# Row means of the layer-2 contexts from two more weight columns, squares on ScalarE

## The chip, the cores and the metric

One Trainium2 chip, all eight cores, each core running the same program on two of the sixteen graphs; no core talks to another. The metric is device microseconds of the slowest core. TensorE multiplies (it writes PSUM banks), VectorE and ScalarE read the banks and work on SBUF, GpSimd works on SBUF only, and SyncE issues the DMAs. Each engine takes its instructions in order; they meet at semaphores.

## The reference

x has 16 graphs of 512 nodes with 384 features; adj is a 512x512 matrix per graph. The first block is a 12-head attention masked by adj, added to x and layer-normed. The second block, two layers of a graph network, is what matters here:

```python
for l in range(L):                                   # L = 2
    m_left, m_right = h @ W_left[l].T, h @ W_right[l].T
    u = triangles of (h @ m_left.T) and (h @ m_right.T), over sqrt(384)
    e = exp(u) * adj
    attention = e / (sum(e, axis=2) + 1e-10)
    ctx = attention @ (h @ W_lin[l].T + b_lin[l])
    mu, sigma = mean(ctx), std(ctx, ddof=1)          # per row
    h = relu((ctx - mu) / (sigma + 1e-3) * ln_a[l] + ln_b[l])
out = layernorm(x1 + h)                              # x1: output of the first block
```

## The kernel before, in words

Everything is in blocks of 128 nodes (NT = 4 tiles per graph) and 128 features (DC = 3 chunks). Every fp32 product is made of three passes over a high and a low part of each operand. After 96 attention tiles (to about 180 us) come four *slots* k: slots 0 and 1 are layer 1 of graphs 0 and 1, slots 2 and 3 are layer 2 of the same graphs. A slot consists of features (h transposed), six sides (m_left and m_right), four value tiles, four rows of scores, four rows of exponentials and four context tiles. TensorE's order for slot k is: contexts of slot k-1, values of k, two score rows, features of k+1, two score rows, sides of k+1; slot 3 ends with its values and contexts. The order on every engine is written out by hand.

A value tile has 384 columns; beside them in SBUF lie two more, a one and a zero, so a context tile (matmul of 386 columns, line 709) brings its row's sum of e in column 384. The normalisation of a context is not divided by that sum: the kernel adds EPS_LN times the sum to the deviation instead (`denominator`, line 1187).

In layer 2 each context tile n of slot 2 goes through `context_centered` (line 1203) on VectorE: bn_stats over the bank, denominator, bn_aggr, then `z = (ctx - mean) * a_row`, which frees the bank (`c_read`). TensorE's context n waits for `c_read` of tile n-2. GpSimd takes the root of the variance (`deviation`, line 1494), VectorE makes the factor and applies it (`scale_context`, line 1222), in pairs of tiles in slot 2 and tile by tile in slot 3. In slot 3, tile 0 goes that way too, and tiles 1, 2 and 3 (ACT_STATS) have their sum, mean and squares made by ScalarE (`context_moments`, line 881): an Identity with accumulation, a 128x1 scaling, a Square with accumulation. Behind that `residual` adds x1, and the final layernorm takes its moments from ScalarE (`closing_squares`, tiles 0 and 1) or VectorE (`closing_moments`, tiles 2 and 3).

At the end of slot 1, VectorE's queue holds in this order: the last `side_lo` (line 1134), memsets of `pick_parts` (lines 1396 and 1399), the low part of the bias (`b_parts`, line 1401), then slot 1's contexts (`context_out`, line 1175), whose line 1180 frees the bank. Over the same stretch GpSimd runs `corners` (line 1484), four TENSOR_TENSOR of 128x384 in SBUF. ScalarE copies the high parts of the sides (line 858) and made the high part of the bias much earlier (line 973). At the end of the slot 2 loop pass VectorE runs `residual_and_shift` (line 1259) and three memsets (`ones_beside`).

Of the kernel before, what the change touches and what calls it, by code (L numbers as in the profile page):

```python
# [28 lines left out]
P = 128  # L29
# [32 lines left out]
ACT_STATS = (1, 2, 3)  # L62
ACT_SQUARES = (0, 1)
# [15 lines left out]
def build(nc, ctx, x, xT, adj, adjT, Wq, bq, Wk, bk, Wv, bv, beta, WT_left, WT_right, WT_lin, b_lin, ln_a, ln_b,  # L79
# [13 lines left out]
    def over(*generations):  # L93
# [8 lines left out]
        if rest:  # L102
# [22 lines left out]
    c_sum, c_mean_neg, c_square = (sb(name, [P, NT]) for name in ("c_sum", "c_mean_neg", "c_square"))  # L125
# [10 lines left out]
    w_names = [(f"weights{n}", [P, 2, DC, D], F32R) for n in range(3)]  # L136
# [23 lines left out]
                      + [(name, [P, D]) for name in ("b_row0", "b_row1", "a_row", "lb_row")]  # L160
                      + [("b_parts", [P, D], F32R), ("pick_parts", [P, P], F32R)])
# [71 lines left out]
    c_summed, c_mean, c_squared = sem("c_summed"), sem("c_mean"), sem("c_squared")  # L233
# [121 lines left out]
    def _(sp):  # L355
# [75 lines left out]
        for dst, src in ((b_row[0], b_lin[0]), (b_row[1], b_lin[1]), (a_row, ln_a[1]), (lb_row, ln_b[1])):  # L431
            sp.dma_start(dst[:, :], src.partition_broadcast(P)).then_inc(rows_loaded, 16)
# [15 lines left out]
    def _(pe):  # L448
# [201 lines left out]
        def value(k, n):  # L650
            r = VAL + n
            w, split = layer_weight(layer(k), 2)
            if n == 0:
                pe.wait_ge(wl_lo, split)
            if k == SLOTS - 1 and n >= 2:
                pe.wait_ge(c_read, k * NT)
            else:
                pe.wait_ge(p_lo, k * OUTS + r - 1)
            if k == 0 and n == 3:
                pe.wait_ge(normed, GROUPS)  # L660
            n_mm = 0
            for s, t in PASSES:
                for h in range(DC):
                    n_mm += 1
                    last = nc.tensor.matmul(value_bank(k, n)[:, 0:D], hT[k % 2][:, s, h, n * P:(n + 1) * P],  # L665
                                            w[:, t, h, :], start=(n_mm == 1), stop=(n_mm == 9 and layer(k) == 0))
            if layer(k):
                pe.wait_ge(b_lo, 1)
                last = nc.tensor.matmul(value_bank(k, n)[:, 0:D], pick_parts[:, :], b_parts[:, :],
                                        start=False, stop=True)  # L670
            last.then_inc(p_done, 1)
# [118 lines left out]
    def _(act):  # L790
# [46 lines left out]
        def layer_weight_hi(n):  # L837
            act.wait_ge(wl_staged[n % 2], (n // 2 + 1) * 16)
            nc.scalar.copy(weights[n % 3][:, 0, :, :], stages[n % 2]).then_inc(wl_hi, 1)  # L839
# [20 lines left out]
        def value_hi(k, n):  # L860
            act.wait_ge(p_done, k * OUTS + VAL + n + 1)
            nc.scalar.copy(slot_vals(k)[:, 0, n, 0:D], value_bank(k, n)[:, 0:D]).then_inc(p_hi, 1)  # L862
# [18 lines left out]
        def context_moments(n):  # L881

            src = context_bank(SLOTS - 1, n)
            done = ACT_STATS.index(n) + 1
            act.wait_ge(c_done, (SLOTS - 1) * NT + n + 1)
            wait(act, c_squared, done - 1)
            nc.scalar.activation(h_f[n % 2][:, 0:D], src[:, 0:D], ACT.Identity, accum_out=c_sum[:, n:n + 1]).then_inc(c_summed, 1)
            act.wait_ge(c_summed, done)
            nc.scalar.activation(c_mean_neg[:, n:n + 1], c_sum[:, n:n + 1], ACT.Copy, scale=-1.0 / D).then_inc(c_mean, 1)
            act.wait_ge(c_mean, done)  # L890
            nc.scalar.activation(h_f[n % 2][:, 0:D], src[:, 0:D], ACT.Square, bias=c_mean_neg[:, n:n + 1],
                                 accum_out=c_square[:, n:n + 1]).then_inc(c_squared, 1)

        def closing_squares(n):

            act.wait_ge(res_done, n + 1)
            nc.scalar.activation(r_mean_neg[:, n:n + 1], r_sum[:, n:n + 1], ACT.Copy, scale=-1.0 / D).then_inc(r_mean, 1)
            act.wait_ge(r_mean, n + 1)
            nc.scalar.activation(stage1[:, 1 + n, :], y[1][:, n, :], ACT.Square, bias=r_mean_neg[:, n:n + 1],
                                 accum_out=r_square[:, n:n + 1]).then_inc(r_squared, 1)  # L900
# [115 lines left out]
    def _(dve):  # L1016
# [120 lines left out]
        def value_lo(k, n):  # L1137
            to = slot_vals(k)
            dve.wait_ge(p_hi, k * OUTS + VAL + n + 1)
            nc.vector.tensor_tensor(to[:, 1, n, 0:D], value_bank(k, n)[:, 0:D], to[:, 0, n, 0:D].bitcast(F32),  # L1140
# [62 lines left out]
        def context_centered(k, n):  # L1203
# [3 lines left out]
            if k == SLOTS - 1 and n in ACT_STATS:  # L1207
                dve.wait_ge(c_squared, ACT_STATS.index(n) + 1)
                denominator(k, n)
                nc.vector.scalar_tensor_tensor(z[:, n, :], src[:, 0:D], c_mean_neg[:, n:n + 1], a_row[:, :], ALU.add,  # L1210
                                               ALU.mult).then_inc(c_read, 1)
                return
# [4 lines left out]
            if k == SLOTS - 1:  # L1217
                dve.wait_ge(res_pool, NT)
            nc.vector.scalar_tensor_tensor(z[:, n, :], src[:, 0:D], mv1[:, n, 0:1], a_row[:, :], ALU.subtract,  # L1219
                                           ALU.mult).then_inc(c_read, 1)  # L1220

        def scale_context(k, i):
# [5 lines left out]
            by_act = k == SLOTS - 1 and tiles[0] in ACT_STATS  # L1228
            nc.vector.scalar_tensor_tensor(dens[:, cols], std[:, cols], (D - 1.0) ** -0.5 if by_act else STD_SAMPLE,
# [129 lines left out]
        for k in range(SLOTS - 1):  # L1359
# [45 lines left out]
        dve.wait_ge(p_done, k * OUTS + VAL)  # L1405
        ones_beside(vals_last)
# [32 lines left out]
    def _(pool):  # L1439
# [25 lines left out]
        def layer_weight_lo(n):  # L1465
            w = weights[n % 3]
            pool.wait_ge(wl_hi, n + 1)
            nc.gpsimd.tensor_tensor(w[:, 1, :, :], stages[n % 2], w[:, 0, :, :].bitcast(F32),  # L1468
# [25 lines left out]
        def deviation(k, i):  # L1494
# [4 lines left out]
            if k == SLOTS - 1 and tiles[0] in ACT_STATS:  # L1499
                pool.wait_ge(c_squared, ACT_STATS.index(tiles[0]) + 1)  # L1500
# [133 lines left out]
```

## Time and profile before

| | us |
|---|---|
| median of 3 runs | 331.61 (331.04 to 332.23) |
| the profiled execution's own time | 330.19 |
| its span, slowest core (core 7) | 328.5 |
| spans of the eight cores | 326.6 to 328.5 |
| granted TensorE clock, mean of each core | 0.987 to 0.989 |
| TensorE busy | 300.5 (91%) |
| VectorE busy | 244.0 (74%) |
| ScalarE busy | 190.6 (58%) |
| GpSimd busy | 108.4 (33%) |

The page of the profile gives these shares first, then the chain of work that ended last, followed back from the last instruction; the waits list who stood for whom; the timeline of one engine lists its instructions in order, with the idle time in front of one in brackets and who ended it. The span runs from the first to the last instruction, and 1.7 us of the execution lie around it.

### The profile page before, as it was taken

How to read it: one execution, taken by the hardware profiler on the slowest of the kernel's cores; microseconds unless marked ns; L12 is line 12 of the kernel's file. 1: busy time of each engine (PE TensorE's matmuls, PEld its weight loads, DVE VectorE, ACT ScalarE, POOL GpSimd, SP SyncE). 2: the span in 40 equal slices, each digit the busy share in tenths (PEclk: the TensorE clock that was granted, in tenths of full speed). 3: DMA queues.
4: the chain of work that ended last, by engine and by line, in shares of the span. 5: the costliest groups of instructions: out<-in, count | busy, mean ns of one | idle time of the engine just before them, and what ended most of it. 6: DMA issues, size and time to landing. Idle time of an engine off the chain costs nothing.

```text
span 328.5 us, 5699 instructions; the slowest of 8 cores (326.6 to 328.5 us)
## 1 busy us (share of the span) xinstructions
PE 300.5 (91%) x1956; PEld 252.3 (77%) x1956; DVE 244.0 (74%) x585; ACT 190.6 (58%) x407; POOL 108.4 (33%) x119
## 2 busy tenths in 40 slices
PE   1998999999999977999999999999999999899980
PEld 0676867877787655677779869999799998798970
DVE  1699677978978798786747983578755587789885
ACT  3467987978978977787650544138411174114564
POOL 5058049950000920054041802930032000545054
PEclk9999999999999999999999999999999999999995
DMA  6913694972322259000029200200000000000013
GB/s 154 265 44 79 158 221 121 280 210 75 98 67 71 51 127 273 25 4 0 3 68 234 75 2 0 72 2 1 0 2 0 2 0 1 0 3 0 2 48 144
DMA packets 17772, 24.49 MB, mean 75 GB/s; under 512 B 3280, under 2 KB 10960, under 8 KB 17744
## 3 DMA queue, kind: packets, MB, share of 16 engines
q1 hardware_dynamic: 17744, 24.13, 28.0%
q8 instruction: 16, 0.26, 0.3%
q14 instruction: 12, 0.10, 0.1%
HBM read 14.95 MB, written 1.57 MB: 50 GB/s over the span
## 4 chain that ended last, share of the span: by engine, by line
PE 61%; DVE 16%; issue 6%; ACT 5%; SPq 4%; DMA 4%; POOL 2%; POOLq 0%; DVEq 0%; ACTq 0%
PE bank L640 13%; PE bank L488 10%; PE bank L665 7%; PE bank L709 7%; PE bank L456 6%; PE bank L504 5%; PE bank L691 4%; PE bank L481 4%; SPq L373 3%; DVE sm L1058 2%; DMA x_raw<-in_xT 2%; DMA k_stack<-k_hi_part 2%; PE bank L463 1%; DVE z L1237 1%; DVE y L1104 1%
## 5 line engine op out<-in xcount | busy, mean ns | idle before, releaser
L821 ACT ACTIVATE sm<-sm,least 128x512 f32<-128x512 f32 x96 | 69.5, 724 | 15.8 <-DVE least L1058 15.0
L1058 DVE CUSTOM_DVE_ANT_0 sm<-bank,bias 128x512 f32<-128x512 f32 x96 | 65.2, 683 | 11.5 <-PE bank L481 10.8
L488 PE MATMUL bank<-ident,sm 128*128 128x128 f32 x384 | 58.6, 275 | 5.9 <-DVE pT L1067 5.4
L488 PEld LDWEIGHTS bank<-ident,sm 128*128 128x128 f32 x384 | 45.4, 141 | 22.1 <-issue 10.0
L1067 DVE COPY pT<-bank 128x512 f32<-128x512 f32 x48 | 32.9, 686 | 12.1 <-PE bank L488 12.1
L456 PE MATMUL bank<-xs,weights 128*128 128x512 f32 x108 | 34.4, 437 | 7.8 <-ACT xs L794 7.8
L481 PE MATMUL bank<-k_stack,q_stack 96*128 96x512 f32 x96 | 41.4, 431 | 0.0
L829 ACT COPY pT<-bank 128x512 f32<-128x512 f32 x48 | 27.7, 577 | 12.2 <-PE bank L488 11.7
L1490 POOL TENSOR_TENSOR m_ends<-m_left 128x384 f32<-128x384 f32 x4 | 4.1, 1027 | 81.7 <-DVE m_right L1134 81.7
L640 PE MATMUL bank<-xs,weights 128*128 128x512 f32 x108 | 29.8, 408 | 1.0 <-DVE m_left L1134 0.5
L456 PEld LDWEIGHTS bank<-xs,weights 128*128 128x128 f32 x108 | 20.6, 206 | 11.7 <-issue 5.8
L709 PE MATMUL bank<-vals,e_part 128*128 128x386 f32 x144 | 26.2, 340 | 1.3 <-DVE z L1219 1.3
L1468 POOL TENSOR_TENSOR weights<-x_raw,weights 128x1152 fp32r<-128x1152 f32 x3 | 8.0, 2672 | 58.6 <-ACT weights L839 58.6
L709 PEld LDWEIGHTS bank<-vals,e_part 128*128 128x128 f32 x144 | 25.5, 189 | 1.9 <-DVE z L1219 1.6
L640 PE MATMUL bank<-hT,weights 128*128 128x512 f32 x108 | 25.7, 394 | 0.8 <-DVE m_left L1134 0.6
L640 PEld LDWEIGHTS bank<-hT,weights 128*128 128x128 f32 x108 | 19.9, 188 | 6.0 <-DVE m_left L1134 1.0
L504 PE MATMUL bank<-pT,v 128*32 128x256 f32 x384 | 23.2, 382 | 0.0
L640 PEld LDWEIGHTS bank<-xs,weights 128*128 128x128 f32 x108 | 18.7, 189 | 4.7 <-DVE m_left L1134 1.0
L862 ACT CAST vals<-bank 128x384 fp32r<-128x384 f32 x12 | 5.8, 480 | 26.8 <-PE bank L665 13.4
L866 ACT ACTIVATE e_row<-e_row 128x512 f32<-128x512 f32 x16 | 10.1, 632 | 19.0 <-DVE e_row L1163 18.8
L481 PEld LDWEIGHTS bank<-k_stack,q_stack 96*128 96x128 f32 x96 | 18.1, 189 | 2.1
L504 PEld LDWEIGHTS bank<-pT,v 128*32 128x32 f32 x384 | 11.2, 109 | 9.9 <-issue 3.1
(172 smaller groups left out, 596.3 us busy)
## 6 DMA issues: line engine op xcount, KB each, us to landing
q_stack<-q_hi_part SPq DMA_DIRECT2D x40, 64.0 KB, 2.0
k_stack<-k_hi_part SPq DMA_DIRECT2D x40, 64.0 KB, 2.4
aT<-in_adjT SPq DMA_DIRECT2D x2, 1024.0 KB, 8.0
x_raw<-in_xT SPq DMA_DIRECT2D x6, 256.0 KB, 6.0
y<-in_x SPq DMA_DIRECT2D x2, 768.0 KB, 5.4
q_stack<-q_lo_part SPq DMA_DIRECT2D x20, 64.0 KB, 2.4
bias<-in_adj SPq DMA_DIRECT2D x1, 1024.0 KB, 9.2
k_stack<-k_lo_part SPq DMA_DIRECT2D x16, 64.0 KB, 2.0
```

The lines of the kernel that those rows point to most:

```text
L456: last = nc.tensor.matmul(to[:, :], w[:, s, h, c * P:(c + 1) * P], xs[:, t, h, :], start=(part == order[0] and h == 0), stop=(part == orde ...
L481: nc.tensor.matmul(ps_s[T % 3][:, :], q_stack[G % 3][:, j, n * P:(n + 1) * P], k_stack[G % 3][:, j, :], start=True, stop=True).then_inc(s_ ...
L488: last = nc.tensor.transpose(ps_t[T % 2][:, m * P:(m + 1) * P], sm[:, T % RING, m * P:(m + 1) * P], ident[:, :])
L504: last = nc.tensor.matmul(ps_o[j * HD:(j + 1) * HD, 2 * h * P:(2 * h + 2) * P].rearrange("p (a q) -> p a q", a=2), v_sb[group_graph(G)][:, ...
L640: last = nc.tensor.matmul(ps_p[bank(k, r)][:, :], w[:, s, h, c * P:(c + 1) * P], hT[k % 2][:, t, h, :], start=(part == 0 and h == 0), stop ...
L665: last = nc.tensor.matmul(value_bank(k, n)[:, 0:D], hT[k % 2][:, s, h, n * P:(n + 1) * P], w[:, t, h, :], start=(n_mm == 1), stop=(n_mm == ...
L691: last = nc.tensor.matmul(to[:, lo:hi], m[:, s, h, t * P:(t + 1) * P], hT[k % 2][:, q, h, lo:hi], start=(n_mm == 1), stop=(n_mm == 9))
L709: last = nc.tensor.matmul(to[:, 0:HW], e_rows[:, s, t, n * P:(n + 1) * P], values[:, q, t, :], start=(n_mm == 1), stop=(n_mm == 3 * NT))
L821: nc.scalar.activation(tile, tile, ACT.Exp, bias=least[:, T % RING:T % RING + 1], scale=-1.0, accum_out=sums[G % 2][:, n, j:j + 1]).then_i ...
L829: nc.scalar.copy(pT[:, phase_buffer(T), j, :, :], ps_t[1][:, :].rearrange("p (m q) -> p m q", m=NT)).then_inc(pt_odd, 1)
L1058: nc.vector.tensor_tensor_reduce(out=sm[:, T % RING, :], in0=ps_s[T % 3][:, :], in1=bias[u][:, t // HG, :], scale=1.0, scalar=BIG, op0=ALU ...
L1067: nc.vector.tensor_copy(pT[:, phase_buffer(T), j, :, :], ps_t[0][:, :].rearrange("p (m q) -> p m q", m=NT)).then_inc(pt_even, 1)
```

## The change

The layer-2 value weights (`weights2`, 384 columns) become 386 wide. Column 384 is zero and column 385 holds minus the mean of the row of W_lin over its 384 outputs; the bias row gets a one and minus its own mean. Value tiles of layer 2 are then 386 columns wide in the matmul and in both copies, and every context tile of layer 2 carries in column 385 the sum of e times the negative means of the values, which is the context row's negative mean. The two constant columns beside slot 3's values are no longer written (`ones_beside(vals_last)` goes).

For all eight layer-2 contexts ScalarE copies that 128x1 column to SBUF (`c_mean_neg`) and squares the tile with it as bias (`context_squares`). VectorE's `context_centered` waits for the squares, then does the denominator and z; bn_stats and bn_aggr go. GpSimd's `deviation` takes the root from the squares. The columns are made at the end of slot 1: four accumulating passes of 128x384 on ScalarE between the last sides (`column_sum`), then on VectorE two memsets, two scalings, a copy, and a subtraction, and the copy of the bias's high part moves from ScalarE's place before slot 1's exponentials to behind these scalings. TensorE waits for `b_lo` before the first value tile of slot 2 rather than before its bias matmul. The closing moments of tile 2 in slot 3 move from VectorE to ScalarE (`ACT_SQUARES` becomes 0, 1, 2).

```diff
-ACT_STATS = (1, 2, 3)
-ACT_SQUARES = (0, 1)
+ACT_SQUARES = (0, 1, 2)
...
-    w_names = [(f"weights{n}", [P, 2, DC, D], F32R) for n in range(3)]
+    w_names = [(f"weights{n}", [P, 2, DC, HW if n == 2 else D], F32R) for n in range(3)]
...
+            if k == NB and n == 0:
+                pe.wait_ge(b_lo, 1)
+            width = HW if layer(k) else D
...
-                    last = nc.tensor.matmul(value_bank(k, n)[:, 0:D], hT[k % 2][:, s, h, n * P:(n + 1) * P],
-                                            w[:, t, h, :], start=(n_mm == 1), stop=(n_mm == 9 and layer(k) == 0))
+                    last = nc.tensor.matmul(value_bank(k, n)[:, 0:width], hT[k % 2][:, s, h, n * P:(n + 1) * P],
+                                            w[:, t, h, 0:width], start=(n_mm == 1), stop=(n_mm == 9 and layer(k) == 0))
...
-        def context_moments(n):
...
+        def context_squares(k, n):
+
+            src = context_bank(k, n)
+            act.wait_ge(c_done, k * NT + n + 1)
+            nc.scalar.copy(c_mean_neg[:, n:n + 1], src[:, D + 1:HW]).then_inc(c_mean, 1)
+            act.wait_ge(c_mean, (k - NB) * NT + n + 1)
+            wait(act, c_squared, (k - NB) * NT + n - 1)
             nc.scalar.activation(h_f[n % 2][:, 0:D], src[:, 0:D], ACT.Square, bias=c_mean_neg[:, n:n + 1],
                                  accum_out=c_square[:, n:n + 1]).then_inc(c_squared, 1)
+
+        def column_sum(c):
+
+            src, to = (stages[1][:, c, :], w_sum[:, c:c + 1]) if c < DC else (b_row[1][:, 0:D], b_sum[:, :])
+            if c == 0:
+                act.wait_ge(p_lo, NB * OUTS + DC)
+            wait(act, summed, c - 1)
+            nc.scalar.activation(h_f[c % 2][:, 0:D], src, ACT.Identity, accum_out=to).then_inc(summed, 1)
...
-                    nc.scalar.copy(b_parts[:, :], b_row[1][:, :]).then_inc(b_hi, 1)
...
             for r in range(DC + 2, 3 * DC):
                 side_hi(k + 1, r)
+                if k == 1:
+                    column_sum(r - DC - 2)
+            if k == 1:
+                act.wait_ge(means_ready, 2)
+                nc.scalar.copy(b_parts[:, :], b_row[1][:, :]).then_inc(b_hi, 1)
...
+        for n in range(NT):
+            context_squares(SLOTS - 2, n)
         for n in RELU_ACT[0]:
             relu(0, n)
...
-        context_moments(1)
+        context_squares(SLOTS - 1, 0)
+        context_squares(SLOTS - 1, 1)
         closing_squares(0)
-        context_moments(2)
-        context_moments(3)
-        closing_squares(1)
+        context_squares(SLOTS - 1, 2)
         for n in closing_pieces(0)[1]:
             layernorm(0, 1, n)
+        context_squares(SLOTS - 1, 3)
+        closing_squares(1)
+        closing_squares(2)
...
-            nc.vector.bn_stats(stats1[:, n, :], src[:, 0:D]).then_inc(c_stats, 1)
+            if k == SLOTS - 1 and n == 0:
+                dve.wait_ge(res_pool, NT)
+            dve.wait_ge(c_squared, (k - NB) * NT + n + 1)
             denominator(k, n)
-            mean_var(k, n)
-            dve.wait_ge(c_mv, k * NT + n + 1)
...
+                nc.vector.memset(w_lin[:, :, :, D:D + 1].bitcast(F32), 0.0)
+                nc.vector.memset(b_row[1][:, D:D + 1], 1.0)
+                dve.wait_ge(summed, DC + 1)
+                nc.vector.tensor_scalar(w_mean_neg[:, :], w_sum[:, :], -1.0 / D, None, ALU.mult).then_inc(means_ready, 1)
+                nc.vector.tensor_scalar(b_row[1][:, D + 1:HW], b_sum[:, :], -1.0 / D, None, ALU.mult).then_inc(means_ready, 1)
+                dve.wait_ge(means_ready, 2)
+                nc.vector.tensor_copy(w_lin[:, 0, :, D + 1:HW], w_mean_neg[:, :].unsqueeze(2)).then_inc(columns_hi, 1)
+                dve.wait_ge(columns_hi, 1)
+                nc.vector.tensor_tensor(w_lin[:, 1, :, D + 1:HW], w_mean_neg[:, :].unsqueeze(2),
+                                        w_lin[:, 0, :, D + 1:HW].bitcast(F32), ALU.subtract)
                 dve.wait_ge(b_hi, 1)
                 nc.vector.tensor_tensor(b_parts[HD:2 * HD, :], b_row[1][HD:2 * HD, :], b_parts[HD:2 * HD, :].bitcast(F32),
                                         ALU.subtract).then_inc(b_lo, 1)
...
-        ones_beside(vals_last)
...
-            if n == NT - 1:
-                closing_moments(1, n - 1)
```

## Rows read from the trace of the kernel before

**Rows 1.** The page: the span and each engine's busy time; columns are busy us (share), xinstructions.

```profile
span 328.5 us, 5699 instructions; the slowest of 8 cores (326.6 to 328.5 us)
...
PE 300.5 (91%) x1956; PEld 252.3 (77%) x1956; DVE 244.0 (74%) x585; ACT 190.6 (58%) x407; POOL 108.4 (33%) x119
```

**Rows 2.** Chain of work that ended last, merged: start us, us, engine, tile, line, xcount.

```profile
201.44 8.49 PE bank L709 x48
209.93 6.26 PE bank L665 x36
...
241.81 8.49 PE bank L709 x48
...
286.50 0.63 DVE z L1219
287.17 2.40 PE bank L709 x12
...
297.76 4.99 PE bank L691 x27
```

**Rows 3.** Waits, 225 to 329 us: who waited for whom, total us, times, longest.

```profile
PE bank L709 <- DVE z L1219: 1.3, 1, 1.3
...
PE bank L691 <- DVE e_row L1161: 0.7, 1, 0.7
```

**Rows 4.** Timeline of VectorE, end of slot 1: start us, us, line op out<-in [idle before].

```profile
243.38 0.39 DVE L1399 MEMSET pick_parts<- 1x128 f32 x2
243.79 0.88 DVE L1401 TENSOR_TENSOR b_parts<-b_row,b_parts 32x384 fp32r<-32x384 f32 x1
...
244.87 0.62 DVE L1180 SCALAR_TENSOR_TENSOR z<-b_row,bank 128x384 f32<-128x384 f32 x1
```

**Rows 5.** Timeline of GpSimd, the same stretch.

```profile
243.24 1.02 POOL L1490 TENSOR_TENSOR m_ends<-m_left 128x384 f32<-128x384 f32 x1 [22.63 <-DVE m_right L1134]
244.22 1.34 POOL L1490 TENSOR_TENSOR h_ends<-xs 128x384 f32<-128x384 f32 x1
```

**Rows 6.** One line, z of layer 1: duration ns min/median/max, first and last start us.

```profile
L1237 DVE TENSOR_SCALAR z<-z,mv,fac x8: 471/474/2835, 217.6 to 259.8; 128x384 f32<-128x384 f32 x8
```

**Rows 7.** Timeline of ScalarE, the last side of slot 2's features.

```profile
241.85 0.59 ACT L858 CAST m_right<-bank 128x512 fp32r<-128x512 f32 x1 [1.45 <-PE bank L640]
```

**Rows 8.** Timeline of VectorE, contexts of slot 2.

```profile
285.70 0.55 DVE L1213 BATCH_NORM_STATS2 stats<-bank 128x6 f32<-128x384 f32 x1
...
294.04 0.97 DVE L1229 SCALAR_TENSOR_TENSOR dens<-std,den 128x2 f32<-128x2 f32 x1 [0.22 <-POOL std L1504]
295.04 0.17 DVE L1233 RECIPROCAL fac<-dens 128x2 f32<-128x2 f32 x1
```

**Rows 9.** Timeline of GpSimd, root of slot 2's second pair and the add behind it.

```profile
293.31 0.69 POOL L1504 TENSOR_TENSOR std<-mv,half 128x2 f32<-128x2 f32 x1 [4.13 <-DVE mv L1196]
293.98 1.99 POOL L1508 TENSOR_TENSOR y<-z,y 128x384 f32<-128x384 f32 x2
```

**Rows 10.** Timeline of ScalarE, mean and squares of the last slot's tile 1.

```profile
315.25 0.20 ACT L889 ACTIVATE c_mean_neg<-c_sum 128x1 f32<-128x1 f32 x1
315.49 0.58 ACT L891 ACTIVATE h_f<-bank,c_mean_neg 128x384 f32<-128x384 f32 x1
315.97 0.19 ACT L891 ACTIVATION_READ_ACCUMULATOR h_f<-bank,c_mean_neg 128x1 f32 x1
```

**Rows 11.** Timeline of VectorE, the tail, tiles 1 to 3.

```profile
316.26 0.16 DVE L1187 TENSOR_SCALAR den<-bank 128x1 f32<-128x1 f32 x1 [0.57 <-ACT h_f L891]
...
320.96 0.61 DVE L1210 SCALAR_TENSOR_TENSOR z<-bank,c_mean_neg,a_row 128x384 f32<-128x384 f32 x1
321.49 0.55 DVE L1273 BATCH_NORM_STATS2 stats<-y 128x6 f32<-128x384 f32 x1
...
322.38 0.16 DVE L1229 SCALAR_TENSOR_TENSOR dens<-std,den 128x1 f32<-128x1 f32 x1
```

**Rows 12.** Timeline of GpSimd, the tail: root of tile 1.

```profile
316.31 0.57 POOL L1501 TENSOR_TENSOR std<-c_square,half 128x1 f32<-128x1 f32 x1 [0.26 <-ACT h_f L891]
```

More of the change, by code:

```diff
@@ L124, in build @@
     shift2 = [sb(f"shift2_{u}", [P, NT]) for u in range(NB)]
-    c_sum, c_mean_neg, c_square = (sb(name, [P, NT]) for name in ("c_sum", "c_mean_neg", "c_square"))
+    c_mean_neg, c_square = (sb(name, [P, NT]) for name in ("c_mean_neg", "c_square"))
+    w_sum, w_mean_neg = sb("w_sum", [P, DC]), sb("w_mean_neg", [P, DC])
+    b_sum = sb("b_sum", [P, 1])
     r_sum, r_mean_neg, r_square = (sb(name, [P, NT]) for name in ("r_sum", "r_mean_neg", "r_square"))
@@ L159, in build @@
                       [(f"e_row{r}", [P, N]) for r in range(3)] + [(f"h_f{r}", [P, N]) for r in range(2)]
-                      + [(name, [P, D]) for name in ("b_row0", "b_row1", "a_row", "lb_row")]
-                      + [("b_parts", [P, D], F32R), ("pick_parts", [P, P], F32R)])
+                      + [(name, [P, HW if name == "b_row1" else D]) for name in ("b_row0", "b_row1", "a_row", "lb_row")]
+                      + [("b_parts", [P, HW], F32R), ("pick_parts", [P, P], F32R)])
     e_row, h_f, b_row, (a_row, lb_row) = new[0:3], new[3:5], new[5:7], new[7:9]
@@ L838, in layer_weight_hi @@
             act.wait_ge(wl_staged[n % 2], (n // 2 + 1) * 16)
[L839 removed]
+            nc.scalar.copy(weights[n % 3][:, 0, :, 0:D], stages[n % 2]).then_inc(wl_hi, 1)
         def feature_hi(k, c):
@@ L861, in value_hi @@
             act.wait_ge(p_done, k * OUTS + VAL + n + 1)
-            nc.scalar.copy(slot_vals(k)[:, 0, n, 0:D], value_bank(k, n)[:, 0:D]).then_inc(p_hi, 1)
+            width = HW if layer(k) else D
+            nc.scalar.copy(slot_vals(k)[:, 0, n, 0:width], value_bank(k, n)[:, 0:width]).then_inc(p_hi, 1)
         def exp_row(k, t):
@@ L898, in closing_squares @@
             act.wait_ge(r_mean, n + 1)
-            nc.scalar.activation(stage1[:, 1 + n, :], y[1][:, n, :], ACT.Square, bias=r_mean_neg[:, n:n + 1],
+            wait(act, r_squared, n - 1)
+            nc.scalar.activation(stage1[:, 1 + n % 2, :], y[1][:, n, :], ACT.Square, bias=r_mean_neg[:, n:n + 1],
                                  accum_out=r_square[:, n:n + 1]).then_inc(r_squared, 1)
@@ L1206, in context_centered @@
             dve.wait_ge(c_done, k * NT + n + 1)
[L1207 to L1212, printed above, removed]
-            nc.vector.bn_stats(stats1[:, n, :], src[:, 0:D]).then_inc(c_stats, 1)
-            denominator(k, n)
-            mean_var(k, n)
-            dve.wait_ge(c_mv, k * NT + n + 1)
-            if k == SLOTS - 1:
-                dve.wait_ge(res_pool, NT)
-            nc.vector.scalar_tensor_tensor(z[:, n, :], src[:, 0:D], mv1[:, n, 0:1], a_row[:, :], ALU.subtract,
+            if k == SLOTS - 1 and n == 0:
+                dve.wait_ge(res_pool, NT)
+            dve.wait_ge(c_squared, (k - NB) * NT + n + 1)
+            denominator(k, n)
+            nc.vector.scalar_tensor_tensor(z[:, n, :], src[:, 0:D], c_mean_neg[:, n:n + 1], a_row[:, :], ALU.add,
                                            ALU.mult).then_inc(c_read, 1)
@@ L1227, in scale_context @@
             dve.wait_ge(c_read, k * NT + tiles[-1] + 1)
-            by_act = k == SLOTS - 1 and tiles[0] in ACT_STATS
-            nc.vector.scalar_tensor_tensor(dens[:, cols], std[:, cols], (D - 1.0) ** -0.5 if by_act else STD_SAMPLE,
+            nc.vector.scalar_tensor_tensor(dens[:, cols], std[:, cols], (D - 1.0) ** -0.5 if layer(k) else STD_SAMPLE,
                                            den[:, cols], ALU.mult,
@@ L1498, in deviation @@
             wait(pool, f_ready, pieces_upto(k, -1))
-            if k == SLOTS - 1 and tiles[0] in ACT_STATS:
-                pool.wait_ge(c_squared, ACT_STATS.index(tiles[0]) + 1)
+            if layer(k):
+                pool.wait_ge(c_squared, (k - NB) * NT + tiles[-1] + 1)
                 nc.gpsimd.tensor_tensor(std[:, cols], c_square[:, cols], half[:, cols], ALU.pow).then_inc(std_ready, 1)
```

22 lines of the change are left out of this document (7 added, 15 removed).

## The prediction, made before the changed kernel ran

> **What bounds the kernel now.** I read the page first: TensorE is busy 300.5 of 328.5 us, VectorE 244.0, ScalarE 190.6 [rows 1]. So time taken off VectorE or ScalarE counts only where TensorE stands, or behind its last matmul. The chain of waits comes next: from slot 1 on it runs through TensorE except in two places, slot 2's contexts and the tail behind the last matmul [rows 2]. The waits name what TensorE stood for after 225 us: 1.3 us in front of context 2 of slot 2, for z on VectorE (the bank's release), and 0.7 us in front of slot 3's third score row, for VectorE's first masked row [rows 3]. Last come the timelines of the engines at the three places that the change touches: the end of slot 1, slot 2's contexts, the tail.
>
> **Part 1, wider values.** A context matmul of 386 columns takes 8.49/48 = 177 ns, a value matmul of 384 columns 6.26/36 = 174 ns [rows 2]. Two graphs times four tiles times ten matmuls are 80, at 3 ns: +0.24 us, all on TensorE in stretches where it does not stand. Both copies of a value tile grow by two columns of 384, beside idle time of their engines: nothing. Three memsets ahead of slot 2's contexts go; they took no time that the next instruction shows.
>
> **Part 2, the four sums on ScalarE.** Between the last sides ScalarE is idle 1.45 us [rows 7]. A sum of 384 columns is about one Square with its accumulator read, 0.67 us from 315.49 to 316.16 [rows 10], so three sums are covered by TensorE's side matmuls, and the fourth ends near 243.1, while VectorE is still in its memsets. Cost nothing. If that cover were gone, each would cost at most 0.67 us.
>
> **Part 3, making the columns on VectorE.** Here is the cost. The new instructions stand in VectorE's queue ahead of slot 1's contexts, and TensorE's context 2 waits for line 1180 of context 0. Before, the memsets end at 243.77, the bias's low part runs from 243.79 to 244.67, and line 1180 from 244.87 to 245.49 [rows 4]. TensorE wants the bank at 241.81 + 8.49/2 = 246.06 [rows 2]. So there are only 0.57 us of cover.
>
> The bias's low part took 0.88 us for 384 columns on 32 partitions. It did not work that long: GpSimd's first corner instruction ran until 243.24 + 1.02 = 244.26, and its second took 1.34 us rather than 1.02 [rows 5]. So this VectorE instruction with both inputs in SBUF waited for the running GpSimd one (0.47 us), then ran for 0.41 us with GpSimd's next held up. The two take turns. A tiny one does so as well: the 128x2 `dens`, issued at 294.04 behind GpSimd's add of 293.98, took 0.97 us, while the reciprocal after it, with one input, took 0.17 [rows 8, 9].
>
> Now the new queue. From 243.8: memsets, then two scalings and a copy, each priced like the reciprocal at 0.17 at most; the subtraction is issued at about 244.35. GpSimd's second corner instruction took the port at 244.26 and holds it to 245.26. The subtraction then runs to 245.4. GpSimd's third, waiting since 245.2, goes next to 246.4, since the bias's low part is issued behind it; that runs 0.41 us to 246.8. Line 1180 starts 0.2 later (as before) and ends at 247.6. TensorE stands for 247.6 - 246.06 = **1.55 us**. The copy of the bias's high part (about 0.5 us on ScalarE after the scalings) ends near 244.7 and hides behind that. Behind this wait is all of VectorE's queue, but what follows has over a microsecond of slack against TensorE, so only TensorE's stall moves the end; TensorE is on the chain from there to slot 2's contexts, so all of it does.
>
> The bounds: if none of these instructions lost a turn, line 1180 would end near 246.0 and the stall would be 0. If the scaling and the copy lose turns too (line 1237, a plain scaling of 384 columns, normally 474 ns, once took 2835 ns [rows 6], issued beside a long GpSimd instruction), it is 2.8. I take 1.55: rows 8 show a two-input instruction of this size waiting, and no row shows it for a one-input instruction of one to three elements.
>
> The Trainium skill has this as a rule, "SBUF — State Buffer", section "Who interferes with whom": a VectorE instruction with two SBUF inputs, or a copy or scaling in a two-port mode, and a GpSimd instruction exclude one another for a whole instruction. The 0.97 us of rows 8 agree for two inputs. Read to the letter for the 128x3 scaling and copy, it would make the stall 2.8 us and the time 332.5: the slower rival below.
>
> **Part 4, slot 2's contexts.** VectorE comes free at 285.70 and did bn_stats, denominator, bn_aggr, then z from 286.50 to 287.13 [rows 2, 8]. Context 0 was finished long before (12 matmuls of 177 ns from 281.68), so with the squares on the idle ScalarE, z starts near 285.8 and ends at 286.4: TensorE resumes 0.7 us earlier. For the next tile, from the end of a context: copy 0.20 and a gap to 0.24, Square and read to 0.91 (315.25 to 316.16 [rows 10]), GpSimd's root 0.15 later (316.31 [rows 12]). Before, TensorE resumed at 287.17; now 286.47. Context 2 ends 2.4 later at 288.87 [rows 2], context 3 12 x 177 ns later at 291.0, squares at 291.9, root at 292.05, against 293.31 [rows 9]: 1.25 us earlier. VectorE's factor, two z and the first masked row hang on that root and move by 1.25, still with the 0.97 of rows 8, as GpSimd's add follows in the same way. TensorE has 0.7 from its earlier start and the 0.7 that it stood [rows 3], so all of 1.25 arrives: **-1.25 us**. Bounds: -0.7 if the masked row doesn't move, -2.0 if `dens` loses its turn no more. Behind it, in slot 3, VectorE and TensorE both start 1.25 earlier, and stay in step.
>
> **Part 5, the tail.** Context 0 of slot 3 now waits for ScalarE instead of doing its own moments: residual about 0.27 later. Tile 1 no longer waits 0.57 us for two passes of ScalarE [rows 11]; its root is bound by GpSimd, which was free 0.26 us before 316.31 [rows 12]. So tiles 1 to 3 run about 0.2 earlier. In tile 3 the closing moments of tile 2 (from 321.49) stood between z and `dens`: z starts 320.96, `dens` 322.38, 1.42 apart [rows 11]; with nothing between, about 0.71 (a z of 0.61 and a release). The sum is **-0.9 us**. What is late next: ScalarE's squares of tile 3 come behind two layernorms, ending at 320.1 against a z at 320.75; its shift for tile 2 gives way to the last tile too. The bounds are 0 (ScalarE or GpSimd ends last instead) and -1.2.
>
> **The sum** against the profiled execution (330.19, span 328.5): +0.24 + 1.55 - 1.25 - 0.9 = -0.36, so 329.8. The median of the runs stands 1.42 above that execution; I carry the difference over: 331.61 - 0.36 = 331.3. A measurement of this kernel can tell about 0.3%, 1.0 us, from no change.
>
> **The rivals.**
> - *An earlier turn* (chance 0.27): the subtraction is issued at 244.35 by my sum, the port changes hands at 244.26. With 0.1 us less it goes first, GpSimd's second runs 244.4 to 245.4, the bias's low part ends at 245.85, line 1180 at 246.67: stall 0.6, time 331.61 + 0.24 + 0.6 - 2.15 = 330.3. For it: memsets and scalings of few elements may take less than 0.17. Against: the semaphore between scaling and copy.
> - *No turns lost at all* (0.05): stall 0, 329.7. Rows 4 and 8 speak against it.
> - *Every added instruction with SBUF inputs loses a turn* (0.18), the slower one: place, the end of slot 1; the scaling waits to 244.3, the copy to 245.5, the subtraction to 246.6, the bias to 247.6, line 1180 ends at 248.85. Stall 2.8, time 332.5. It decides from a stall of 1.9 (2.15 - 0.24); over 2.9, or with the gains at their lower bounds, it is slower by over 0.3%. For it: line 1237's 2835 ns [rows 6]. Against: a few elements may never use both ports.
> - *The tail gains nothing* (0.10): ScalarE has the closing squares of tiles 1 and 2 and three layernorms behind the last squares; if those end last, part 5 is 0 and the time 332.2.
>
> **How the numbers follow.** My forecast has 0.40. Faster by over 1.0 needs the earlier turn or none lost, or larger gains in parts 4 and 5: 0.33. Slower by over 1.0 needs the four turns with smaller gains, or something that no row shows: 0.13. The rest, 0.54, is within 0.3%. The range, 329.6 to 332.8, runs from no lost turn to four with a little less gain.
>
> **What would show it.** TensorE's wait in front of context 2 of slot 1 (none before): 1.5 us if part 3 is right; VectorE's subtraction taking about 0.9 us rather than 0.1, and the bias's low part 1.4. The 1.3 us wait in slot 2 shrinks to 0.6, the 0.7 us wait of line 691 to nearly 0. The distance from TensorE's last matmul to the end shrinks by 0.9. The forecast is wrong if the stall is under 0.6 or over 2.5, or if ScalarE or GpSimd ends the tail.

## The result, and the profile after

The changed kernel takes 333.64 us (median of 7 runs, 332.79 to 335.02) against 331.04 for the kernel before beside it: a ratio of 1.0075 [1.0054, 1.0097]. It is slower, by about 2.5 us, and lies outside the range of the prediction. The prediction added its sum to 331.61, 0.57 above the 331.04 that the kernel before takes beside it, so the change itself was missed by more than the time: -0.36 forecast, +2.6 measured. The profiled execution took 333.64 us as well, and its span is 331.9 against 328.5 [rows 1]. Every ratio here compares fast runs alone, while the medians are of all runs; where some fell in the slower state of a die (one of seven of the kernel before, one of five with the columns unused, two of seven with the columns earlier, one of ten with bn_stats again), the median of the fast ones alone is 330.91, 336.54, 329.02 and 330.25.

The page of the changed kernel, span and busy time:

```profile
span 331.9 us, 5721 instructions; the slowest of 8 cores (329.9 to 331.9 us)
...
PE 304.4 (92%) x1956; PEld 255.2 (77%) x1956; DVE 242.5 (73%) x576; ACT 196.2 (59%) x427; POOL 107.9 (33%) x120
```

VectorE lost 1.5 us and ScalarE gained 5.6, as the change says. TensorE gained 3.9 with the same 1956 matmuls: more than the two wider value stages (6.36 us instead of 6.26 each) can give. Half of that, 1.9, lies ahead of slot 2's sides, where the change touches nothing but one small copy on ScalarE (busy 217.0 before, 219.0 after); 1.55 lies in slot 1's contexts (8.49 and 10.04). So something besides waiting made TensorE slow there. The chain of waits of the changed kernel, the end of slot 1 (start us, us, what), shows where:

```profile
234.74 8.47 PE bank L642 x36
243.23 0.60 ACT m_right L862
243.85 0.69 DVE m_right L1153
245.76 0.89 DVE weights L1417
246.71 0.92 issue
247.63 1.33 DVE b_parts L1422
249.16 0.63 DVE z L1200
249.84 5.82 PE bank L713 x24
```

Before, this part of the chain was one unbroken line of 48 context matmuls in 8.49 us [rows 2]. Now it runs through ScalarE and VectorE, and the 24 matmuls behind them take 5.82 us where half of 8.49 would be 4.25. VectorE's timeline (start us, us, line, operation, out<-in, count) gives the price of each new instruction:

```profile
244.52 0.17 DVE L1407 MEMSET pick_parts<- 128x128 f32 x1
244.76 0.39 DVE L1410 MEMSET pick_parts<- 1x128 f32 x2
245.19 0.48 DVE L1414 TENSOR_SCALAR w_mean_neg<-w_sum 128x3 f32<-128x3 f32 x1
...
245.58 0.14 DVE L1415 TENSOR_SCALAR b_row<-b_sum 128x1 f32<-128x1 f32 x1
245.76 0.88 DVE L1417 CAST weights<-w_mean_neg 128x3 fp32r<-128x3 f32 x1
246.68 0.94 DVE L1419 TENSOR_TENSOR weights<-w_mean_neg,weights 128x3 fp32r<-128x3 f32 x1
247.63 1.33 DVE L1422 TENSOR_TENSOR b_parts<-b_row,b_parts 32x386 fp32r<-32x386 f32 x1
248.99 0.16 DVE L1207 TENSOR_SCALAR den<-bank 128x1 f32<-128x1 f32 x1
249.16 0.62 DVE L1200 SCALAR_TENSOR_TENSOR z<-b_row,bank 128x384 f32<-128x384 f32 x1
```

GpSimd's timeline of the same stretch, its four corner instructions:

```profile
244.62 1.02 POOL L1507 TENSOR_TENSOR m_ends<-m_left 128x384 f32<-128x384 f32 x1 [22.69 <-DVE m_right L1153]
245.60 1.01 POOL L1507 TENSOR_TENSOR h_ends<-xs 128x384 f32<-128x384 f32 x1
246.57 1.02 POOL L1507 TENSOR_TENSOR m_ends<-m_right 128x384 f32<-128x384 f32 x1
247.55 0.99 POOL L1507 TENSOR_TENSOR h_ends<-xs 128x384 f32<-128x384 f32 x1
```

Read the two side by side. VectorE's scaling, copy and subtraction end at 245.67, 246.64 and 247.62; GpSimd's next instructions begin at 245.60, 246.57 and 247.55. Each of VectorE's waited for the running one of GpSimd and went ahead of the next. The bias's low part ends 0.4 us behind GpSimd's last (248.96 and 248.54), and that is its own work. The 128x3 scaling and the 128x3 copy have one input each and lose a turn all the same; the 128x1 scaling doesn't. Then the windows of the same core (stretch, us, busy of PE, PEld, DVE, ACT and POOL with counts, granted clock, DMA share, GB/s):

```profile
247.40:249.80 2.40, 0.01 (x1) 0.00 (x0) 2.34 (x6) 0.00 (x0) 1.14 (x2) 0.92 0.00 0
249.80:251.00 1.20, 1.16 (x4) 1.17 (x5) 1.04 (x3) 0.00 (x0) 0.00 (x0) 0.50 0.00 0
251.00:252.00 1.00, 1.00 (x5) 1.00 (x4) 0.00 (x0) 0.00 (x0) 0.00 (x0) 0.50 0.00 0
252.00:253.00 1.00, 1.00 (x5) 1.00 (x4) 0.00 (x0) 0.00 (x0) 0.00 (x0) 0.60 0.00 0
253.00:254.00 1.00, 1.00 (x8) 1.00 (x7) 0.41 (x2) 0.00 (x0) 0.00 (x0) 1.00 0.00 0
```

TensorE stands for 2.4 us, and near the end of that the clock falls to 0.50, its lower level of 1.2 GHz, until about 252.8. The matmuls run at about five per us instead of eight. TensorE's waits after 225 us (who waited for whom, total us, times, longest) answer to [rows 3]:

```profile
PE bank L713 <- DVE z L1200: 2.4, 1, 2.4
...
PE bank L713 <- DVE z L1231: 0.5, 1, 0.5
```

The first is new. The second was 1.3, and the 0.7 in front of slot 3's third score row is gone. VectorE's last tile of the tail answers to [rows 11]:

```profile
325.07 0.61 DVE L1231 SCALAR_TENSOR_TENSOR z<-bank,c_mean_neg,a_row 128x384 f32<-128x384 f32 x1
325.79 0.16 DVE L1240 SCALAR_TENSOR_TENSOR dens<-std,den 128x1 f32<-128x1 f32 x1
```

From z to `dens` it is 0.72 now, where it was 1.42.

**A yardstick.** The cores reach slot 2's last side matmuls anywhere from 231 to 237 us, and kernels that are alike up to there differ in it by as much. So parts are compared over one stretch: from the start of that group of 36 matmuls to the start of VectorE's last instruction. Before, it is 92.2 to 92.3 us in all eight cores; after, 94.3 to 94.6 in all eight. So the changed stretch costs 2.0 to 2.3 us. The slowest core before and after (core 7, 92.28 and 94.32) splits as follows: from the first context matmul of slot 1 to the next value group 8.49 and 12.47 (+3.98); the tail from TensorE's last group to VectorE's last instruction 15.43 and 14.51 (-0.92); what lies between, with slot 2's contexts, -1.0. The profiled executions differ by 3.45, of which the 1.4 left over arises before slot 2's sides, outside this stretch (1.0 of it stands already when TensorE comes to its wait in the attention tiles, 117.09 and 116.09); the medians differ by 2.6.

### The profile page after: what moved, and what is told of

The parts are those of the page before. It is cut to its first block, busy times and chain, and to the rows that moved or that the text cites. A ratio compares the mean times of both kernels' runs of the same rounds, so it can differ in the third digit from the quotient of the medians.

```text
span 331.9 us, 5721 instructions; the slowest of 8 cores (329.9 to 331.9 us)
## 1 busy us (share of the span) xinstructions
PE 304.4 (92%) x1956; PEld 255.2 (77%) x1956; DVE 242.5 (73%) x576; ACT 196.2 (59%) x427; POOL 107.9 (33%) x120
## 4 chain that ended last, share of the span: by engine, by line
PE 65%; DVE 18%; issue 6%; ACT 4%; DMA 4%; SPq 1%; POOL 1%; POOLq 0%; DVEq 0%; ACTq 0%
PE bank L642 13%; PE bank L490 11%; PE bank L713 8%; PE bank L670 7%; PE bank L506 6%; PE bank L483 5%; PE bank L458 5%; PE bank L695 4%; DMA stage<-in_Wq 3%; PE bank L465 3%; DVE sm L1077 2%; DVE pT L1086 1%; DVE z L1248 1%; DVE e_row L1181 1%; DVE stats L1112 1%
## 5 line engine op out<-in xcount | busy, mean ns | idle before, releaser
L490 PE MATMUL bank<-ident,sm 128*128 128x128 f32 x384 | 59.4, 278 | 5.6 <-DVE pT L1086 5.2
L490 PEld LDWEIGHTS bank<-ident,sm 128*128 128x128 f32 x384 | 46.5, 142 | 21.4 <-issue 9.6
L713 PE MATMUL bank<-vals,e_part 128*128 128x386 f32 x144 | 27.8, 352 | 2.9 <-DVE z L1200 2.4
L713 PEld LDWEIGHTS bank<-vals,e_part 128*128 128x128 f32 x144 | 26.7, 198 | 3.8 <-DVE z L1200 2.7
L867 ACT CAST vals<-bank 128x384 fp32r<-128x384 f32 (+1 forms) x12 | 5.8, 480 | 28.6 <-PE bank L673 15.0
```

Of the source, the lines that this page charges most:

```text
L490: last = nc.tensor.transpose(ps_t[T % 2][:, m * P:(m + 1) * P], sm[:, T % RING, m * P:(m + 1) * P], ident[:, :])
L713: last = nc.tensor.matmul(to[:, 0:HW], e_rows[:, s, t, n * P:(n + 1) * P], values[:, q, t, :], start=(n_mm == 1), stop=(n_mm == 3 * NT))
```

## The experiments

The first four ran on one chip: the turns, the columns without their use, the columns earlier, and a stand of TensorE without the columns. The other six ran on another.

**Hold GpSimd's corners back** until the bias's low part is done; VectorE's queue stays as changed.

```diff
# GpSimd's program, at the end of a slot's pass, changed kernel
                 diagonals(1)
+            if k == 1:
+                pool.wait_ge(b_lo, 1)
             if k + 1 < SLOTS:
```

> The changed kernel, with GpSimd's corner instructions at the end of slot 1 held back until the bias's low part is written (b_lo); nothing else. Port theory: VectorE's scaling, copy, subtraction and bias part lose their turns to the corners and cost 2.43 us of TensorE stall, and the stall takes TensorE's clock down for a further 1.6 us. Then here the four instructions take about 0.15, 0.15, 0.15 and 0.45 us, the stall is under 0.4 us, the clock stays at full level, and the time is 4.0 us under the changed kernel's: about 329.3 where before gives 331.0. Rival, the semaphores between the small instructions are the cost: the stall stays above 1.5 us and the time above 331.

329.84 us, 0.9973 [0.9947, 1.0000] of the kernel before. VectorE's timeline:

```profile
244.51 0.16 DVE L1414 TENSOR_SCALAR w_mean_neg<-w_sum 128x3 f32<-128x3 f32 x1
...
244.77 0.17 DVE L1417 CAST weights<-w_mean_neg 128x3 fp32r<-128x3 f32 x1
244.97 0.17 DVE L1419 TENSOR_TENSOR weights<-w_mean_neg,weights 128x3 fp32r<-128x3 f32 x1
245.31 0.55 DVE L1422 TENSOR_TENSOR b_parts<-b_row,b_parts 32x386 fp32r<-32x386 f32 x1 [0.18 <-ACT b_parts L1003]
```

And GpSimd's first corner instruction:

```profile
245.94 1.03 POOL L1507 TENSOR_TENSOR m_ends<-m_left 128x384 f32<-128x384 f32 x1 [24.70 <-DVE b_parts L1422]
```

The same instructions on the same data take 0.16, 0.17, 0.17 and 0.55 us instead of 0.48, 0.88, 0.94 and 1.33. Nothing but GpSimd's instructions was moved, so the 2.6 us between are turns lost to GpSimd. The semaphores between the small instructions, the other cause that was thought of, are the same in both kernels and cost nothing that shows here. TensorE shows no stand for context 2, and the 48 matmuls take 8.73, against 8.44 where nothing is late: z of context 0 ends at 246.69, just as TensorE wants the bank (242.35 + 4.24 = 246.59). The yardstick is 90.5 to 90.6.

**The columns made but not used**: the columns as in the changed kernel, all moments as before.

```diff
# against the changed kernel, cut
-ACT_SQUARES = (0, 1, 2)
+ACT_STATS = (1, 2, 3)
+ACT_SQUARES = (0, 1)
...
+            nc.vector.bn_stats(stats1[:, n, :], src[:, 0:D]).then_inc(c_stats, 1)
             denominator(k, n)
-            nc.vector.scalar_tensor_tensor(z[:, n, :], src[:, 0:D], c_mean_neg[:, n:n + 1], a_row[:, :], ALU.add,
+            mean_var(k, n)
...
+            nc.vector.scalar_tensor_tensor(z[:, n, :], src[:, 0:D], mv1[:, n, 0:1], a_row[:, :], ALU.subtract,
```

> The columns are made and the value tiles are 386 wide as in the change, but the layer-2 contexts, their roots and the closing moments are done as in the kernel before (bn_stats on VectorE in slot 2 and for tile 0, ScalarE's three passes for the others). Theory: only the cost is left: stall 2.4, slow clock 1.6, wider values 0.2, so 4.2 us slower than before, about 335.2. Rival, the clock loss came by chance in the one profile: 2.6 us slower, 333.6. Rival, the squares on ScalarE cost more than they bring: under 333.

337.12 us, 1.0180 [1.0145, 1.0215]. The yardstick is 96.8 to 97.0, some 2.4 above the changed kernel and 4.6 above the kernel before. TensorE's timeline has the same stand and the same slow matmuls:

```profile
249.65 6.05 PE L714 MATMUL bank<-vals,e_part 128*128 128x386 f32 x24 [2.44 <-DVE z L1199]
```

So making the columns costs about 4.6 us in this stretch, and using them gives about 2.4 back. The time says more than the stretch: by the ratio it is some 6 us over the kernel before, where 4.2 were expected. What that is above 4.6, some 1.3 us, lies outside the stretch, and no experiment here explains it.

**The columns earlier.** ScalarE sums at the start of slot 1's pass; VectorE's part stands between slot 2's sides, before GpSimd's corners are due.

```diff
# against the changed kernel, cut
# ScalarE
                     act.wait_ge(rows_loaded, 6 * 16)
+                    for c in range(DC + 1):
+                        column_sum(c)
                 exp_row(k, 0)
...
                 side_hi(k + 1, r)
-                if k == 1:
-                    column_sum(r - DC - 2)
-            if k == 1:
-                act.wait_ge(means_ready, 2)
+                if k == 1 and r == DC + 2:
+                    act.wait_ge(means_ready, 2)
# VectorE
                 side_lo(k + 1, r)
+                if k == 1 and r == DC + 2:
+                    nc.vector.memset(pick_parts[:, :].bitcast(F32), 0.0).then_inc(pick_ready, 1)
...
+                if k == 1 and r == DC + 3:
+                    dve.wait_ge(b_hi, 1)
...
             if k == SLOTS - 2:
                 residual_and_shift(1)
-            if k == 1:
-                nc.vector.memset(pick_parts[:, :].bitcast(F32), 0.0).then_inc(pick_ready, 1)
...
```

> The changed kernel with the sums on ScalarE at the start of slot 1's pass (idle there) and VectorE's column instructions between two side_lo of the same pass, where GpSimd is idle. Theory: no stall in front of context 2 of slot 1 and no slow clock; memsets and bias part are out of the way as well, so about 329.2, 0.5% under before, a little under or equal to the run with the corners held. Rival: the sums delay the first exponentials and the sides wait, giving back 0.5 us or more.

329.67 us, 0.9933 [0.9903, 0.9964]; a second time, on the other chip, 329.50 us, 0.9950 [0.9930, 0.9970]. VectorE's timeline:

```profile
237.94 0.17 DVE L1417 TENSOR_TENSOR weights<-w_mean_neg,weights 128x3 fp32r<-128x3 f32 x1
238.77 0.69 DVE L1153 TENSOR_TENSOR m_right<-bank,m_right 128x512 fp32r<-128x512 f32 x1 [0.67 <-ACT m_right L862]
239.49 0.55 DVE L1421 TENSOR_TENSOR b_parts<-b_row,b_parts 32x386 fp32r<-32x386 f32 x1
```

The subtraction and the low part fit into VectorE's idle time between the sides. The yardstick is 90.5 and the 48 context matmuls take 8.44. So the idea of the change holds, and the place of the new instructions cost it its gain. The second run's record:

> The early columns once more, on the same chip as the spread shift and with five rounds, to compare the two. As before: 0.6% under the kernel before, and 90.5 us from the last sides to VectorE's last instruction.

**A stand of TensorE with nothing of the change.** The kernel before, with seven, five or six `bn_stats` of 128x384 behind the bias's low part on VectorE. They write to buffers that nothing reads then and leave nothing out. The three differ in the length of TensorE's stand alone.

```diff
# kernel before, VectorE, behind the bias's low part (k == 1)
                                         ALU.subtract).then_inc(b_lo, 1)
+                nc.vector.bn_stats(stats[:, 0, :], stage1[:, 0, :])
+                nc.vector.bn_stats(stats[:, 1, :], stage1[:, 1, :])
...
```

> The kernel before, with seven useless bn_stats (0.465 us each, one SBUF input) on VectorE behind the bias's low part, so that TensorE stands at context 2 of slot 1 for 7 x 0.465 - 0.57 = 2.7 us. Theory that a stall of this length takes the clock down: context matmuls behind it at half rate for some 3 us, total +4.2 us, 335.2. Rival, the clock loss has to do with the change's own instructions or with chance: +2.7 us, 333.7, clock at full level.

> The kernel before with five useless bn_stats in the same place: TensorE stands for 2.60 - 2 x 0.46 = 1.7 us at context 2 of slot 1. Theory that the clock loss needs a longer stand than this: the 24 context matmuls behind it last about 4.35 us, as the 24 behind slot 2's 1.3 us wait do, and from the last sides of slot 2 on to the last VectorE instruction the run is 1.9 us longer than before. Rival, the clock falls at any added stall: those matmuls last about 5.8.

> The same with six bn_stats: a stand of 2.15 us. Either level is possible for the clock; if the 24 matmuls behind it last 4.35 us, the stall that I forecast (1.55) and one half a microsecond longer would both have left the clock alone, and the loss belongs to the last turn that VectorE lost. If they last over 5, the loss comes with any stand of this kind over 1.7.

Seven: 334.96 us, 1.0121 [1.0091, 1.0151]. Five and six have one time each, 332.65 and 335.94, beside a median of 330.97. The yardstick is 94.2 to 94.3 with five, 2.0 over the kernel before, and 96.5 to 96.7 with seven. TensorE's timelines, first with seven (its slowest core, 7), then with five (core 0):

```profile
249.26 6.05 PE L709 MATMUL bank<-vals,e_part 128*128 128x386 f32 x24 [2.60 <-DVE z L1180]
```

```profile
246.84 4.52 PE L709 MATMUL bank<-vals,e_part 128*128 128x386 f32 x24 [1.69 <-DVE z L1180]
```

Behind 2.60 us the 24 matmuls are slow, behind 1.69 they aren't. Six instructions, a stand of 2.15, fell in between: seven cores were slow and one was not. TensorE's timeline on core 0 and on core 7:

```profile
247.86 6.05 PE L709 MATMUL bank<-vals,e_part 128*128 128x386 f32 x24 [2.15 <-DVE z L1180]
```

```profile
249.95 4.50 PE L709 MATMUL bank<-vals,e_part 128*128 128x386 f32 x24 [2.15 <-DVE z L1180]
```

And the windows of core 0 and of core 7 over 250 to 253 us (the last three numbers are clock, DMA share, GB/s):

```profile
250.00:251.00 1.00, 1.00 (x5) 1.00 (x4) 0.13 (x2) 0.00 (x0) 0.00 (x0) 0.50 0.00 0
251.00:252.00 1.00, 1.00 (x5) 1.00 (x4) 1.00 (x3) 0.00 (x0) 0.00 (x0) 0.50 0.00 0
252.00:253.00 1.00, 1.00 (x5) 1.00 (x4) 0.02 (x1) 0.00 (x0) 0.00 (x0) 0.58 0.00 0
```

```profile
250.00:251.00 1.00, 1.00 (x6) 1.00 (x7) 0.96 (x2) 0.00 (x0) 0.00 (x0) 1.00 0.00 0
251.00:252.00 1.00, 1.00 (x8) 1.00 (x7) 0.00 (x0) 0.00 (x0) 0.00 (x0) 1.00 0.00 0
252.00:253.00 1.00, 1.00 (x7) 1.00 (x6) 0.64 (x3) 0.00 (x0) 0.00 (x0) 1.00 0.00 0
```

This is the cleanest pair of the study: one kernel, one execution, the same stand. The yardstick is 96.25 in the seven slow cores and 94.70 in core 7. The difference, 1.55 us, is the price of the clock alone. The slow clock comes behind the stand and is not a matter of the columns or of the turns that they lose, since neither is in this kernel.

**The same in the attention tiles, with shorter stands.** That 1.69 us left the clock alone holds for this place. Around 117 us, in every kernel here, TensorE stands for 1.40 us, works for 1.64 and stands for 1.10. In the kernel before, seven cores go on at full clock and core 2 does not; TensorE's timelines behind the second stand, on core 2 and on core 7, and the windows behind them:

```profile
116.85 1.09 PE L488 MATMUL bank<-ident,sm 128*128 128x128 f32 x4 [1.10 <-DVE pT L1067]
117.00:118.00 1.00, 1.00 (x5) 0.98 (x6) 1.00 (x7) 0.62 (x2) 0.00 (x0) 0.50 0.53 129
```

```profile
118.83 0.63 PE L488 MATMUL bank<-ident,sm 128*128 128x128 f32 x4 [1.10 <-DVE pT L1067]
119.00:120.00 1.00, 1.00 (x10) 0.86 (x9) 1.00 (x7) 0.62 (x2) 0.00 (x0) 1.00 0.40 100
```

In the changed kernel cores 0 and 7 lose it there, which is 0.4 of the 1.9 us that TensorE's busy time gained ahead of slot 2's sides. In the run with six instructions, core 4 lost it at about 29 us, behind a stand of 1.47 that all other cores passed at full clock. A fall there costs little: from the second stand's end to slot 2's sides it is 114.63 us in core 2 and 114.53 in core 7 of the kernel before, 114.91 in core 7 and 114.70 in core 1 of the changed one.

**Slot 2's contexts with bn_stats again**, on top of the earlier columns, and **tile 2's closing moments on VectorE again**, on top of the same.

```diff
# against the earlier columns, VectorE's context_centered
+            if k == NB:
+                nc.vector.bn_stats(stats1[:, n, :], src[:, 0:D]).then_inc(c_stats, 1)
+                denominator(k, n)
+                mean_var(k, n)
...
```

```diff
# against the earlier columns
-ACT_SQUARES = (0, 1, 2)
+ACT_SQUARES = (0, 1)
...
             context_centered(k, n)
+            if n == NT - 1:
+                closing_moments(1, n - 1)
             scale_context(k, n)
```

> The kernel with the early columns, but slot 2's contexts by bn_stats and bn_aggr on VectorE and the root of that variance, as in the kernel before; slot 3 stays as in the change. Theory: this takes back the gain of slot 2 alone: the waits of 1.3 and 0.7 us of TensorE return, and the run is 1.3 us slower than with the early columns (329.7 or so becomes 331.0). Rival, the gain comes from the removed memsets or the shorter queue in general: under 0.5 us.

> The kernel with the early columns, but the closing moments of tile 2 in slot 3 back on VectorE between z and dens of tile 3, as before. Theory: 0.7 of the tail's 0.9 us is this move, so from TensorE's last group to VectorE's last instruction it takes 0.7 us more than the 14.5 us of the early columns, and the time is 0.7 us up. Rival, ScalarE's longer queue takes the place of VectorE's: no difference.

330.34 us, 0.9978 [0.9955, 1.0001], and 330.10 us, 0.9982 [0.9955, 1.0008]. The times can't tell these two from the earlier columns, but the stretches can. With bn_stats in slot 2 it is 77.4 us from the sides to TensorE's last group, instead of 76.0, and both of TensorE's waits of [rows 3] are back:

```profile
PE bank L713 <- DVE z L1232: 1.3, 1, 1.3
PE bank L695 <- DVE e_row L1179: 0.7, 1, 0.7
```

With tile 2's moments on VectorE the tail is 15.19 instead of 14.50, and the 76.0 stay.

**The shift for the last slot, spread out.** What was left in slot 2 was a wait of 0.5 us for VectorE, which did the residual's shift, one add of 128x1536, ahead of the contexts. Here it is four adds of one tile each: three behind value tiles, one between the sides.

```diff
# against the earlier columns, VectorE, cut
-            nc.vector.tensor_tensor(y_lb, y[u][:, :, :], lb_row[:, :].unsqueeze(1).to_broadcast([P, NT, D]),
-                                    ALU.add).then_inc(y_lb_ready, 1)
+            nc.vector.tensor_tensor(y_lb[:, n, :], y[u][:, n, :], lb_row[:, :], ALU.add).then_inc(y_lb_ready, 1)
...
                     value_lo(k, n)
+                    if k == NB and n < NT - 1:
+                        residual_and_shift(1, n)
...
                 side_lo(k + 1, r)
+                if k == NB and r == DC + 2:
+                    residual_and_shift(1, NT - 1)
...
-            if k == SLOTS - 2:
-                residual_and_shift(1)
```

> The kernel with the early columns, and the sum of x1 and the layernorm's shift (residual_and_shift, one 2.6 us instruction ahead of slot 2's contexts) cut in four tiles of about 0.56 us: three between the value_lo of slot 2, where VectorE waits 1.2 us each time, one behind the first of the last sides. Theory: TensorE's last wait in slot 2's contexts (0.53 us) goes and the sides of slot 3 stay fed, so from the last sides of slot 2 to VectorE's last instruction 90.5 becomes 90.0; time 0.4 to 0.6 us under the early columns beside it. Rival: the tiles delay value_lo or the masked rows and TensorE waits there instead: no gain or a loss.

328.70 us, 0.9932 [0.9908, 0.9956], the lowest median measured here; it beats the kernel before and the changed one. The yardstick is 89.7 against 90.5. Slot 2's contexts in TensorE's timeline are one unbroken group:

```profile
283.25 8.62 PE L713 MATMUL bank<-vals,e_part 128*128 128x386 f32 x48
291.70 0.83 PE L688 MATMUL bank<-h_ends,m_ends 128*128 128x128 f32 x6
```

Against the earlier columns beside it (329.50), the medians are 0.8 us apart, as the stretch says; their intervals overlap, and the first run of the earlier columns had the same ratio (0.9933). So it is the stretch, and not the time, that shows the gain.

## Why the prediction was wrong

**Part 3 failed, twice.** The place and the mechanism were right: VectorE's new instructions took turns with GpSimd's corners, and TensorE stood in front of context 2 of slot 1. The step that failed is "I take 1.55: rows 8 show a two-input instruction of this size waiting, and no row shows it for a one-input instruction of one to three elements." The scaling of 128x3 took 0.48 us and the copy 0.88, where 0.17 was assumed for each. The stand was 2.43. That is close to the slower rival's 2.8, and its reason was the right one; its count of turns was near too (the scaling, the copy, the subtraction 0.94, the bias 1.33). The subtraction and the bias were forecast at 0.9 and 1.4. The absence of a row was taken as evidence for the cheap side, though line 1237's 2835 ns [rows 6] already showed a one-input scaling of 384 columns waiting. The prediction's own sign of being wrong, a stall over 2.5, would not have caught this: at 2.43 the stall alone stays under it.

The Trainium skill, "VectorE: DVE Perf Modes", section "Mode 2×_2P", sorts these instructions as the runs did: a copy or scaling of SBUF to SBUF uses both ports if its outermost dimension over one is even, or odd and the same in source and destination. The rows agree: 128x3 (0.48 and 0.88 us beside GpSimd, 0.16 and 0.17 without) waits, 128x1 (0.14) doesn't. Together with the section on interference that the prediction cites, it would have given four turns.

**The missing term.** No step and no rival had the clock: TensorE's matmuls behind the stand were put at full rate without a reason given. Behind the stand of 2.43 us TensorE ran at 1.2 GHz until about 252.8, and the 24 matmuls took 5.66 to 5.90 instead of 4.35 (the second half of slot 2's contexts before, 287.17 [rows 2] to 291.52, also behind a stand). That is 1.3 to 1.55 us, as in the kernel with six instructions (1.55). In core 7 the 12.47 us from slot 1's first context matmul to the next value group are 4.38 up to the stand, 2.43 of it, and 5.66 behind it. Against 8.49 that is the stand, 1.31 for the clock, and 0.23 that comes with any stand at full clock (4.38 and 4.35 for a half, not 4.25). So part 3 cost 3.98 us in this core and up to 4.2 in others, where 1.55 was forecast: 2.4 to 2.65 of the 3.0 between the forecast change (-0.36) and the measured one (+2.6). The slower rival, with 2.8 for the stand and nothing for the clock, came to 332.5, still below the lowest of the seven runs, 332.79.

**Part 1** was right in size: +0.1 us for each of the two value stages, 0.24 forecast for both.

**Part 2** was right in that the sums cost TensorE nothing. The last sum ended at 244.33 on ScalarE, still within VectorE's memsets (to 245.15).

**Part 4** was right: -1.25 forecast; 77.4 to 76.0, or -1.35, by the kernel with bn_stats back in slot 2, and -1.34 in core 7 of the changed kernel itself (from slot 2's contexts to slot 3's values, 21.70 and 20.36). Its two signs came as written: the 1.3 us wait shrank to 0.5 (0.6 forecast), the 0.7 us wait went. `dens` still loses its turn (0.95 us).

**Part 5** was right: -0.9 forecast, -0.92 measured (15.43 to 14.51), of which 0.69 is tile 2's closing moments (0.71 forecast). Neither ScalarE nor GpSimd took over the tail, so that rival fell. The parts of the sum came too: the first residual is 0.25 later (0.27 forecast), z of tile 3 0.23 earlier (0.2 forecast).

Put together with the measured size of part 3, the prediction's own sum over the stretch becomes +0.2 + 3.98 - 1.3 - 0.9 = +2.0 in core 7, against 2.04 measured. The rest of the difference of the medians, about half a us, is within what the start of the stretch varies by; no experiment here looked for its cause.

## What to carry to other kernels

A few columns are no measure of what an instruction costs: on VectorE, beside a run of GpSimd instructions of 1 us, every one that takes turns with GpSimd (here those with two inputs in SBUF, and the scaling and the copy of 128x3) costs up to one of those, so count such instructions in the queue, and put them where GpSimd is idle. Where a change makes TensorE stand in the middle of dense work, add to the stand what the matmuls behind it would take at half rate (here 1.3 to 1.55 us), as a rival with a chance of its own, also where the stand is shorter than 2 us. Where no row shows whether a class of instructions waits, give both ends equal weight, instead of reading the silence as free.

## What the runs showed of the hardware that was not expected

TensorE's clock fell behind stands of 2.43 and 2.60 us in all eight cores, behind 2.15 in seven of eight, behind 1.69 in none. The stand of 2.15 us had both outcomes in one execution, so at that length it could go either way. Nor is 1.69 a safe length elsewhere: in the attention tiles it fell behind stands of 1.40 and 1.10 us with 1.64 of work between them, in one of eight cores of the kernel before and in two of the changed one, and behind a single stand of 1.47 in one core. The Trainium skill, "TensorE: Matmul & The Clock Gate", Part 1, gives half and full rate as this gate's two states; the windows agree, with 0.50 and 1.00 and mixed values only where the change falls inside a stretch.

A VectorE copy of three columns took 0.88 us beside GpSimd and 0.17 without, a factor of five; the 128x1 scaling took 0.14 and 0.15.
